# Causal blocks of 64 by 64 in the score loop, and head statistics from accumulated sums

### Which function is being tuned?

```python
def _layernorm(x, axis=-1, eps=1e-05):
    m = jnp.mean(x, axis=axis, keepdims=True)
    v = jnp.var(x, axis=axis, keepdims=True)
    return (x - m) / jnp.sqrt(v + eps)

def mlstm_cell(q, k, v, ...):          # q, k, v: 128 x 256; 8 heads of 32
    ig = (concat(q, k, v) @ igate_w.T + igate_b).T
    fg = (concat(q, k, v) @ fgate_w.T + fgate_b).T
    cs = jnp.cumsum(jax.nn.log_sigmoid(fg), axis=1)
    fg_mat = cs[:, :, None] - cs[:, None, :]
    mask = jnp.tril(jnp.ones((Slen, Slen), dtype=bool))
    log_D = jnp.where(mask, fg_mat, -jnp.inf) + ig[:, None, :]
    max_log_D = jnp.max(log_D, axis=-1, keepdims=True)
    D_mat = jnp.exp(log_D - max_log_D)
    qk = jnp.einsum('hsd,htd->hst', qh, kh) / np.sqrt(DH)
    C = qk * D_mat
    normalizer = jnp.maximum(jnp.abs(C.sum(axis=-1, keepdims=True)), jnp.exp(-max_log_D))
    h = jnp.einsum('hst,htd->hsd', C / (normalizer + EPS), vh)
    h = h.transpose(1, 0, 2).reshape(Slen, D)
    mu, var = h.mean(-1, keepdims=True), h.var(-1, keepdims=True)
    return (h - mu) / jnp.sqrt(var + LN_EPS) * ln_scale

# 32 batches of 128 rows, 256 columns
x = x + tanh(g_xattn) * mlstm_cell(_layernorm(x), ctx, ctx, ...)
# top 2 of 8 experts for each row, capacity 1024 rows, 256 -> 1024 -> 256 with GELU
x = x + tanh(g_ffn) * moe(_layernorm(x), wg, w1, b1, w2, b2)
```

### Which lines change?

Scores only for causal blocks, other head statistics.

Keys and queries are each cut into an early and a late half of 64. Late queries keep all 128 keys (8 heads by 64 columns). Early queries see only the 64 early keys, and two heads share one set of columns: partitions 0 to 63 hold heads 0 to 3, partitions 64 to 127 heads 4 to 7. That is 768 columns in place of 1024. The causal mask goes into spare rows of the exponents' own operands. The value rows of early keys are loaded once more from the input, into `v_low`, six batches deep, with ones and zeros beside them. The scores and the head sums take two matmuls a head in place of one. The mean of the heads comes from a sum that the scaling accumulates, finished on GpSimd, and the variance from a ScalarE Square with an accumulated sum.

```diff
+    SH = S // 2
+    CW = HEADS * SH + HEADS // 2 * SH
+    LATE = HEADS * SH
+    LOW = 6
...
-    m_dram = nc.dram_tensor("m_scratch", [PARTS, HALVES, GB, HG, HEADS, S], BF16, kind="Internal").ap()
+    m_dram = nc.dram_tensor("m_scratch", [PARTS, HALVES, 2, GB, HG, HEADS, S // 2], BF16, kind="Internal").ap()
...
+        def early_values(b, j, c):
+            at = v_low[:, (b % LOW * 2 + c) * P + j * DH:(b % LOW * 2 + c) * P + (j + 1) * DH]
+            ones = LOW * 2 * P + c * DH
+            return bass.AP(at.tensor, at.offset, [list(at.ap[0]), [ones - (b % LOW * 2 + c) * P - j * DH, 2], [1, DH]])
...
-                sp.dma_start(m_dram[:, t].rearrange("q j r h s -> (j r h) q s"), parts[:, 1, :, t]).then_inc(part_st[t], 16)
+                for late in range(2):
+                    sp.dma_start(m_dram[:, t, late].rearrange("q j r h s -> (j r h) q s"),
+                                 parts[:, 1, :, t, late * SH:(late + 1) * SH]).then_inc(part_st[t], 16)
...
-                sp.dma_start(z_lhs[PARTS:PARTS + KA, slots],
+                sp.dma_start(z_lhs[PARTS:PARTS + KA, slots, 0:S],
                              a_dram[t, j:j + 2, r].rearrange("j h q s -> (h q) j s")).then_inc(z_ld[k], 16)
-                sp.dma_start(z_rhs[0:PARTS, slots],
-                             m_dram[:, t, j:j + 2, r].rearrange("q j h s -> q j (h s)")).then_inc(z_ld[k], 16)
+                sp.dma_start(z_rhs[0:PARTS, slots, 0:LATE],
+                             m_dram[:, t, 1, j:j + 2, r].rearrange("q j h s -> q j (h s)")).then_inc(z_ld[k], 16)
+                for c in range(DC):
+                    hs = slice(c * NJ, (c + 1) * NJ)
+                    sp.dma_start(z_lhs[DC * PARTS:DC * PARTS + NJ * PARTS, slots, S + c * SH:S + (c + 1) * SH],
+                                 a_dram[t, j:j + 2, r, hs, :, 0:SH].rearrange("j h q s -> (h q) j s")).then_inc(z_ld[k], 16)
+                    sp.dma_start(z_rhs[c * PARTS:(c + 1) * PARTS, slots, LATE:CW],
+                                 m_dram[:, t, 0, j:j + 2, r, hs].rearrange("q j h s -> q j (h s)")).then_inc(z_ld[k], 16)
+                if 2 * p >= LOW:
+                    sp.wait_ge(h_ps, 2 * p - LOW + 2)
+                lows = v_low[:, 0:LOW * 2 * P].rearrange("p (b c d) -> p b c d", c=2, d=P)
+                for c in range(DC):
+                    sp.dma_start(lows[c * SH:(c + 1) * SH, 2 * p % LOW:2 * p % LOW + 2, c],
+                                 ctx_in[2 * p:2 * p + 2, 0:SH, c * P:(c + 1) * P].rearrange("b p d -> p b d")).then_inc(z_ld[k], 16)
...
+            cols = z_rhs[:, 0].rearrange("p (h s) -> p h s", s=SH)
+            nc.gpsimd.affine_select(out=cols, in_=cols, compare_op=ALU.is_ge, fill=MASKED, base=SH,
+                                    pattern=[[0, CW // SH], [1, SH]], channel_multiplier=-1).then_inc(rt_c, 1)
...
+            keys = z_lhs[:, :, SH:2 * S].rearrange("p t (n s) -> p t n s", s=SH)
+            nc.gpsimd.affine_select(out=keys, in_=keys, compare_op=ALU.not_equal, fill=1.0, base=-SH,
+                                    pattern=[[0, 4], [0, 3], [-1, SH]], channel_multiplier=1).then_inc(lhs_c, 1)
...
+            def head_mean(b):
+                pool.wait_ge(hn_done, b + 1)
+                nc.gpsimd.tensor_scalar(h_nm[:, b % 2], h_sum[:, b % 2], -1.0 / D, None, ALU.mult).then_inc(hnm_done, 1)
+
             def head_rstd(b):
                 k = b % 2
-                pool.wait_ge(h_stat, b + 1)
-                nc.gpsimd.tensor_scalar(h_var[:, k], h_mv[:, k, 1:2], LN_EPS, None, ALU.add).then_inc(h_pool, 1)
+                pool.wait_ge(hsq_done, b + 1)
+                nc.gpsimd.tensor_scalar(h_var[:, k], h_ss[:, k], 1.0 / D, LN_EPS, ALU.mult, ALU.add).then_inc(h_pool, 1)
...
-                nc.scalar.activation(decay[:, k].rearrange("p (j c s) -> p c j s", j=NJ, s=S),
-                                     ps[:, 0:2, :].rearrange("p c (j s) -> p c j s", s=S), ACT.Exp).then_inc(exp_done, 1)
...
+            def head_squares(b):
+                act.wait_ge(hnm_done, b + 1)
+                if b >= 1:
+                    act.wait_ge(hsq_done, b)
+                nc.scalar.activation(x_sq[:, 1], hn[:, b % 2].rearrange("p h e -> p (h e)"), ACT.Square, bias=h_nm[:, b % 2],
+                                     accum_out=h_ss[:, b % 2]).then_inc(hsq_done, 1)
...
+                if live(b - HEAD_LAG, B):
+                    head_squares(b - HEAD_LAG)
...
             def exponents(b):
                 t = b % 4
-                pe.wait_ge(z_ld[t // 2], 32 * (b // 4 + 1))
+                pe.wait_ge(z_ld[t // 2], 16 * 8 * (b // 4 + 1))
                 if b >= 1:
                     pe.wait_ge(exp_done, b)
-                for n in range(2):
-                    nc.tensor.matmul(ps[:, n, :], z_lhs[:, t], z_rhs[:, t, n * 512:(n + 1) * 512], start=True, stop=False)
-                    last = nc.tensor.matmul(ps[:, n, :], ident_bf[:], mask_bf[:].rearrange("p j s -> p (j s)"), start=False, stop=True)
-                last.then_inc(z_ps, 1)
+                nc.tensor.matmul(ps[:, 0, 0:LATE], z_lhs[:, t, 0:S], z_rhs[:, t, 0:LATE], start=True, stop=True)
+                nc.tensor.matmul(ps[:, 1, 0:CW - LATE], z_lhs[:, t, S:2 * S], z_rhs[:, t, LATE:CW],
+                                 start=True, stop=True).then_inc(z_ps, 1)
+
 
             def scores(b):
...
-                        last = nc.tensor.matmul(ps[:, 2 + j, c * S:(c + 1) * S], kT[js, b, c], qT[js, b, c], start=True, stop=True)
+                        nc.tensor.matmul(ps[:, 2 + j, c * SH:(c + 1) * SH], kT[js, b, c], qT[js, b, c, SH:S], start=True, stop=True)
+                for c in range(DC):
+                    for j in range(NJ):
+                        js = slice(j * DH, (j + 1) * DH)
+                        last = nc.tensor.matmul(ps[c * SH:(c + 1) * SH, 2 + j, S:S + SH], kT[js, b, c, 0:SH], qT[js, b, c, 0:SH],
+                                                start=True, stop=True)
                 last.then_inc(s_ps, 1)
...
-                for h in range(HEADS):
-                    last = nc.tensor.matmul(ps[:, sums_bank(b), h * VW:(h + 1) * VW], cT[:, k, place(h) * S:(place(h) + 1) * S],
-                                            values_and_ones(b, h), start=True, stop=True)
+                for j in range(NJ):
+                    at = j * 3 * SH
+                    for c in range(DC):
+                        h = c * NJ + j
+                        hs = slice(h * VW, (h + 1) * VW)
+                        nc.tensor.matmul(ps[SH:S, sums_bank(b), hs], cT[:, k, at + c * SH:at + (c + 1) * SH],
+                                         values_and_ones(b, h), start=True, stop=True)
+                        last = nc.tensor.matmul(ps[0:SH, sums_bank(b), hs], cT[:, k, at + 2 * SH:at + 3 * SH],
+                                                early_values(b, j, c), start=True, stop=True)
...
-                nc.vector.scalar_tensor_tensor(out=cT[:, k].rearrange("p (j x) -> p j x", j=NJ), in0=ps[:, 2:6, 0:DC * S],
+                nc.vector.scalar_tensor_tensor(out=cT[:, k].rearrange("p (j x) -> p j x", j=NJ), in0=ps[:, 2:6, 0:3 * SH],
...
-                nc.vector.tensor_tensor(hn[:, k], hp(b)[:, :, 0:DH], rden[:, k].unsqueeze(2).broadcast_to([P, HEADS, DH]),
-                                        ALU.mult).then_inc(hn_done, 1)
-
-            def head_stats(b):
-                dve.wait_ge(hn_done, b + 1)
-                nc.vector.bn_stats(h_st[:, b % 2], hrow[:, b % 2]).then_inc(p1_seq, 1)
-
-            def head_mean(b):
-                dve.wait_ge(p1_seq, 4 * b + 4)
-                nc.vector.bn_aggr(h_mv[:, b % 2], h_st[:, b % 2]).then_inc(h_stat, 1)
+                dve.wait_ge(p1_seq, 3 * b + 3)
+                if b >= 2:
+                    dve.wait_ge(hnm_done, b - 1)
+                nc.vector.scalar_tensor_tensor(out=hn[:, k], in0=hp(b)[:, :, 0:DH], scalar=1.0,
+                                               in1=rden[:, k].unsqueeze(2).broadcast_to([P, HEADS, DH]), op0=ALU.mult,
+                                               op1=ALU.mult, accum_out=h_sum[:, k]).then_inc(hn_done, 1)
 
             def head_center(b):
                 k = b % 2
-                dve.wait_ge(h_stat, b + 1)
-                nc.vector.scalar_tensor_tensor(out=h_sc[:, k], in0=hrow[:, k], scalar=h_mv[:, k, 0:1], in1=ls[:],
-                                               op0=ALU.subtract, op1=ALU.mult).then_inc(hsc_done, 1)
+                dve.wait_ge(hnm_done, b + 1)
+                nc.vector.scalar_tensor_tensor(out=h_sc[:, k], in0=hrow[:, k], scalar=h_nm[:, k], in1=ls[:],
+                                               op0=ALU.add, op1=ALU.mult).then_inc(hsc_done, 1)
```

More of the change, by code:

```diff
@@ L137, in flamingo_block @@
         nmT = sb("nmT", [P, HALVES, P], stack=cell)
-        mask_bf = sb("mask_bf", [P, 4, S], BF16, stack=cell)
-        z_lhs = sb("z_lhs", [P, 4, S], BF16, stack=cell)
-        z_rhs = sb("z_rhs", [P, 4, HEADS * S], BF16, stack=cell)
```

(96 more changed lines are left out.)

### What does the profiler show before the change?

How to read it: one execution, slowest core, us unless ns; L and a number is a source line. 1 busy time by engine, 2 the same in 40 slices (tenths; PEclk the granted TensorE clock), 3 DMA queues, 4 the chain that set the end, 5 groups by cost and what they waited for, 6 DMA issues and landing times.

```text
span 629.3 us, 12496 instructions
## 1 busy us (share of the span) xinstructions
PE 564.9 (90%) x4565; PEld 486.9 (77%) x4581; DVE 392.6 (62%) x846; ACT 286.8 (46%) x495; POOL 297.4 (47%) x414
## 2 busy tenths in 40 slices
PE   7988999999973319899999999999999999999992
PEld 6875777777741316799899899899899899899892
DVE  5945888888867944765565565565665665664610
ACT  3763466666652534453453443443443443543410
POOL 6401455555561764234744744744735744641334
PEclk9997999999997758999999999999999999999997
DMA  8900012222361112416326326426316425420333
GB/s 260 350 23 18 13 64 71 71 72 73 136 218 51 10 30 74 168 18 183 56 34 185 58 31 182 60 31 178 59 25 184 61 32 176 66 27 8 34 34 34
DMA packets 48698, 54.41 MB, mean 86 GB/s; under 512 B 10336, under 2 KB 44320, under 8 KB 48528
## 3 DMA queue, kind: packets, MB, share of 16 engines
q1 hardware_dynamic: 36368, 36.80, 18.0%
q0 software_dynamic: 12288, 17.05, 16.9%
HBM read 35.48 MB, written 18.35 MB: 86 GB/s over the span
## 4 chain that ended last, share of the span: by engine, by line
PE 79%; DVE 8%; issue 4%; POOL 4%; ACT 3%; DMA 1%; SPq 1%; ACTq 0%; POOLq 0%; DVEq 0%
PE ps L1059 10%; PE ps L1058 10%; PE ps L1057 10%; PE ps L1041 10%; PE ps L1043 9%; PE ps L1042 9%; PE ps L944 7%; PE ps L880 2%; PE ps L1026 2%; PE ps L926 2%; PE ps L935 2%; ACT decay L707 1%; PE ps L863 1%; PE ps L957 1%; PE ps L852 1%
## 5 line engine op out<-in xcount | busy, mean ns | idle before, releaser
L626 POOL DMA_INDIRECT out_dram<-y_w,s_ix x64 | 103.5, 1617 | 160.7 <-ACT y_w L809 148.7
L1057 PE MATMUL ps<-w2h,hh 128*128 128x256 f32 x512 | 145.2, 284 | 0.0
L1059 PE MATMUL ps<-w2h,hl 128*128 128x256 f32 x512 | 144.4, 282 | 0.0
L1058 PE MATMUL ps<-w2l,hh 128*128 128x256 f32 x512 | 144.2, 282 | 0.0
L799 ACT ACTIVATE hf<-ps,b_cols 128x512 f32<-128x512 f32 x128 | 88.1, 689 | 79.7 <-PE ps L1043 79.6
L1041 PE MATMUL ps<-xh,w1h 128*128 128x512 f32 x256 | 101.2, 395 | 2.5 <-DVE xl L1467 2.5
L1043 PE MATMUL ps<-xh,w1l 128*128 128x512 f32 x256 | 101.0, 395 | 0.0
L1042 PE MATMUL ps<-xl,w1h 128*128 128x512 f32 x256 | 101.0, 394 | 0.0
L1057 PEld LDWEIGHTS ps<-w2h,hh 128*128 128x128 f32 x512 | 96.5, 188 | 0.0
L1058 PEld LDWEIGHTS ps<-w2l,hh 128*128 128x128 f32 x512 | 96.4, 188 | 0.0
L1059 PEld LDWEIGHTS ps<-w2h,hl 128*128 128x128 f32 x512 | 96.4, 188 | 0.0
(11 more groups left out here) (187 smaller groups left out, 808.1 us busy)
## 6 DMA issues: line engine op xcount, KB each, us to landing
w_raw<-in_L_ffn_w_dram SPq DMA_DIRECT2D x16, 1024.0 KB, 7.2
x_all<-in_x_dram SPq DMA_DIRECT2D x8, 512.0 KB, 8.2
c_all<-in_ctx_dram SPq DMA_DIRECT2D x8, 512.0 KB, 9.0
xn_scratch<-xn SPq DMA_DIRECT2D x16, 256.0 KB, 2.2
out_dram<-x_all SPq DMA_DIRECT2D x8, 512.0 KB, 3.6
out_dram<-zero_tile SPq DMA_DIRECT2D x1, 1024.0 KB, 9.8
b_all<-in_L_ffn_b_dram SPq DMA_DIRECT2D x1, 1024.0 KB, 5.8
xg<-xn_scratch,g_ix POOLq DMA_INDIRECT x64
```

What stands on the lines that cost most here:

```text
L626: nc.gpsimd.indirect_dma_start(out, bass.IndirectOffsetOnAxis(ap=s_ix[:, k, j:j + 1], axis=0), y_w[:, k, j], None, compute_op=ALU.add).the ...
L1057: nc.tensor.matmul(o, hh[:, k, m, js], w2h[:, wk, m], start=(m == 0), stop=False)
L1058: nc.tensor.matmul(o, hh[:, k, m, js], w2l[:, wk, m], start=False, stop=False)
L1059: last = nc.tensor.matmul(o, hl[:, k, m, js], w2h[:, wk, m], start=False, stop=(m == HC - 1))
```

### How fast was the old version?

| what | value |
|---|---|
| time, median of 3 | 629.98 us |
| the profiled execution: its own time / its span | 631.2 us / 629.3 us |
| mean granted TensorE clock | 0.957 |
| busy share: PE / DVE / ACT / POOL | 90% / 62% / 46% / 47% |
| the head loop | from about 50 to about 185 us |
| DMA, mean over the span | 86 GB/s |

### Did it help?

Faster: a run takes 1.3% less time than it did.

The changed kernel takes 623.42 us (median of 4 runs, 621.01 to 623.88) where the kernel before takes 630.88 us (4 runs, 629.9 to 632.12): a ratio of 0.9873, 95% interval 0.9839 to 0.9907. The profiled executions span 618.8 and 629.3 us, 10.5 us apart where the medians are 7.5 apart: the profiled execution of the changed kernel was its fastest (621.01 us, mean granted TensorE clock 0.949; the other three took 623.09 to 623.88 us at 0.940 to 0.948).

What follows compares the result with a forecast made beforehand. The prediction took a two-batch ring of waits to bound the head loop, with TensorE close behind and the limit afterwards. It summed 630 - 13 (loop) + 2.5 (start) to about 619.5 us, 80% between 608 and 637.

Steps and rivals of the forecast that it cites:

- What bounded the loop before: Head loop: a ring of waits over two batches, 7.6 us, about 3.8 a batch; TensorE has little room, 109.4 of 114 busy.
- TensorE as the limit after, at 3.4 us a batch: Head loop after the change: TensorE becomes the limit; sums 1.9 us again, scores 0.8, turn 0.3, exponents 0.33, plus gaps.
- A gain of 0.4 us a batch: Head loop: 0.4 us a batch falls away, 13 us over 32 batches.
- The forecast's ring after the change: Head loop: the ring of waits over two batches drops from 7.6 to about 6.3 us, 3.15 a batch.
- The statistics as a gain: Head loop: DVE statistics of 0.42 and 0.18 us go; accumulated sum adds some 0.1; ScalarE gets 0.7 us of squares.
- The start: Before the loop: eight small transfers instead of two, 0.3 us each to issue; with the extra store, 2.5 us lost.
- The way to the slower side: Head loop: halved head-sum matmuls cost 85 to 90 ns each, TensorE 4.3 us a batch, kernel about 645 us; slower 0.20.

### Why was the prediction right in its direction, and which steps failed?

The change was forecast at 619.5 us and measured at 623.42, against 630.88 before: faster, within the range, by 7.5 us where about 10.5 had been forecast. The main cause of the measured gain is that TensorE, which set the pace of the head loop before, has about 0.9 us less to do per batch: it is busy for 2.9 us of each in place of 3.8. Above all, the head sums on two halves of the array's columns run side by side: 1.0 us in place of 1.9. The causal blocks with the old statistics took 618.59 us, so they carry the whole gain. With the same matmuls put in two groups by half, so that most run alone, the sums took 1.9 us again and the kernel 629.78 us: 6.4 us of the gain were gone.

- **What bounded the loop before.** The forecast named a ring, a chain of waits that closes on itself, over two batches (7.6 us, 3.8 a batch) from VectorE's weighting over the scaled heads, head sums and exponents back to the decay, with TensorE close behind. This step failed: a batch took 3.97 us. With the new statistics alone, VectorE had 0.5 us less to do in that ring and the loop stayed at 3.97 us a batch, with TensorE busy for 69.3 of 70 us. TensorE's sequence is enough to set it: head sums 1.9, exponents and mask 0.9, scores 0.7, the turn 0.2 and, spread over four batches, the router's 0.2, together 3.9 us. The ring was a near-equal limit just below; the 109.4 busy of 114 us was the better sign.
- **TensorE as the limit after, at 3.4 us a batch.** This failed in its largest term. The halved head sums were said to take 1.9 us again, with twice the instructions at half the price each. That price was right, 0.06 us, but two kinds run at once, so they took 1.0. The Trainium skill, "TensorEngine Tiling (Array Packing)", section "Key Properties", says that different tiles can load weights and multiply in parallel; the trace agrees, with one pair every 0.06 us when they alternate and one instruction every 0.06 us when they do not. The scores (0.9 us, forecast 0.8) and the exponents (0.42, forecast 0.33) were sized nearly rightly.
- **A gain of 0.4 us a batch.** The number came out (3.97 to 3.55), but by luck and not for the reason given. TensorE's busy time would allow about 2.9 us; the loop was held at 3.55 by a ring that the change itself closed, 3.52 us once round. The squares of the heads on ScalarE stand behind ScalarE's norm, the norm waits for GpSimd's bias, and GpSimd reaches the bias only behind the head deviation, which waits for the head squares. The forecast counted the squares as 0.7 us of ScalarE load with room to spare (3.1 to 3.3 us) and did not follow what waits for what. Moving the row deviation ahead of the head deviation on GpSimd, with the same instructions, brought 3.27 us a batch and 616.21 us.
- **The forecast's ring after the change.** It was put at 6.3 us for two batches, but its own terms add up to 6.0: 7.6 less 0.24 for the decay, 0.30 for the weighting, 0.60 for the statistics and 0.55 for the exponents, plus 0.1. With head sums of 1.0 us that is 5.1, or 2.6 a batch. In batches 2 to 5 the decays start 2.7 to 2.8 us apart (59.61, 62.34, 65.14, 67.81), which is near it; no run shows this ring setting the pace by itself.
- **The statistics as a gain.** They were counted as one: 0.6 us off VectorE. Alone they made the kernel 0.45% slower, 634.44 us against 631.17, and the causal blocks without them took 618.59, 4.8 us less than both together. The second half of the change takes back some of what the first half gave.
- **The start.** 2.5 us were forecast for six more transfers and one more store; the first exponents came 3.15 us later and the first decay 2.3. Across the changed kernel and the three variants that keep its eight transfers the first decay came 2.3 to 3.9 us later, in the variant with the old two 1.0.
- **Behind the loop.** Nothing was forecast for the drain, the stretch from the last decay to the routing. It grew by 2.0 us, from 18.5 to 20.4. The same ring runs there at up to 3.8 us a batch, and from 170 to 176 us TensorE's clock was at 0.50, where it had stayed at 1.00 before. With the head sums grouped, the same statistics and the clock at 1.00 it took 20.2 us; with bn_stats kept, also at 1.00, 18.1. So most of this is the statistics' price too.

In sum over the one pair of profiled executions: -15.9 from the first to the last decay (-13 forecast), of which 5.7 lie ahead of the decay of batch 6, then +2.3 at the start, +2.0 in the drain, -0.3 in the routing and +1.5 in the experts, together -10.5 (the rows are rounded). That this equals the forecast's -10.5 is chance, and the medians give -7.5. In the experts TensorE's clock fell to 0.50 for some 3 us, where it had stayed at 1.00 in the one profile of the kernel before; the variant that keeps all 1024 columns shows the fall as well, and whether the change brings it is not shown. The way to the slower side, TensorE at 4.3 us a batch because halved matmuls do not cost half, did not occur: each cost half. Its terms, 2.8 for the sums, 1.1 for the scores, 0.33 and 0.3, add up to 4.5, not 4.3.

### What carries over to other kernels?

When a statistic moves to other engines, do not count its load alone: write down what it waits for, what stands behind it in program order on each engine, and whether that closes a circle; add up that circle for one iteration, and the next one below it as well. If a matmul must be cut into two that use half the array's columns each, issue the two halves alternately: here that was worth 6.4 us against the same matmuls in two groups. And when a busy share of 96% and a ring of waits both explain a pace, take work out of the ring alone before believing in it.

### What did the runs show of the hardware that was not expected?

- Weight loads and matmuls on the lower and the upper 64 columns of the array overlap almost fully, in f32 with 64 streamed columns: 32 instructions in about 1.0 us alternately, 1.9 us in two groups. Even in groups, three of each kind in the middle overlapped, across the boundary of the groups.
- The scores of late queries, 128 weight columns and 64 streamed in place of 128, barely got cheaper: 0.60 us for 16 instructions, 0.66 before. Those with 64 weight columns took 0.30. So the streamed columns mattered little here; how much of the 0.30 is due to fewer weight columns and how much to the two halves of the array working side by side, no run separates.
- A GpSimd operation on one number per partition took 0.19 to 0.22 us, the row mean 0.40, a power 0.57, and each wait between two of them some 0.07. Seven such operations kept GpSimd busy for 2.3 us of a 3.55 us batch: small statistics are not free on an engine that is only 65% busy.
- One and the same wait of TensorE, 1.89 us ahead of the second block of expert matmuls, was followed by a granted clock of 1.00 in the kernel before and by 0.50 for some 3 us in the changed one. There the matmuls of 512 columns started 0.43 us apart in place of 0.23.
